# Reordering TensorE's transposes and VectorE's copies inside a software-pipelined two-layer decoder

### What does this kernel compute?

```python
x = _layernorm(x + self_attention_16_heads(x))               # norm 0 (step_a, before the part changed here)
x = _layernorm(x + softmax(x @ ctx.T * scale + mask) @ ctx)  # norm 1: tile t
x = _layernorm(x + fp8_round(clip(x / s_in)) * s_in @ w_dq.T + bias)        # norm 3: tile c
q, k, v = (gelu(x @ W1 + b1) @ W2 + b2 for each of q, k, v)
x = _layernorm(x + layernorm((q @ k.T / scale * tril) @ v) * ln_w + ln_b)   # norms 4 and 5: tile c
x = _layernorm(x + softmax((x @ Wq + bq) @ (ctx @ Wk + bk).T * scale) @ (ctx @ Wv + bv))  # norm 6: tile d, x
logits = x @ wg.T + bg; weights = softmax(top 2 of 8)
out = sum_e (silu(x @ Wgate[e].T) * (x @ Wup[e].T)) @ Wdown[e].T * weights[:, e]
x = _layernorm(x + out)
```

### Which lines change?

On TensorE the transposes of the expert weights in steps 0 to 2 move behind the value matmuls and the transpose of X3; the transpose of X3 moves ahead of the first third of the second attention's scores; the matmuls with w1 move ahead of the second third. On VectorE the first `normal` moves ahead of `copy_probabilities`, and the copy of the context's second piece, which stood ahead of both in steps 0 and 1, stands behind the first two parts of `quantise` in every step.

```diff
@@ TensorE, fused(s)
-                if 0 <= s < 3:
-                    for n in range(3 * s, min(3 * s + 3, EX)):
-                        moe(n)
                 if s == T + 1:
...
                         values_of(YS, x, third)
                     if s == T + 2:
                         counting(3)
+                if live(c):
+                    pe.wait_ge(CS["x3"], c + 1)
+                    if live(d):
+                        pe.wait_ge(YS["qT"], 2 * d + 2)
+                    nc.tensor.transpose(P_X3T, X3, ident).then_inc(CS["xt"], 1)
+                if 0 <= s < 3:
+                    for n in range(3 * s, min(3 * s + 3, EX)):
+                        moe(n)
                 if live(d) and s <= T:
                     pe.wait_ge(XS["max"], min(t + 1, T))
                     pe.wait_ge(YS["qT"], 2 * d + 2)
                     wait(pe, YS["p"], d)
                     scores(YS, q2T, d, 0)
                 if live(c):
-                    pe.wait_ge(CS["x3"], c + 1)
-                    if live(d):
-                        pe.wait_ge(YS["qT"], 2 * d + 2)
-                    nc.tensor.transpose(P_X3T, X3, ident).then_inc(CS["xt"], 1)
-                if live(d) and s <= T:
-                    scores(YS, q2T, d, 1)
-                if live(c):
                     pe.wait_ge(CS["xT"], c + 1)
                     for n in range(3):
                         m = nc.tensor.matmul(P_H[:, 128 * n:128 * (n + 1)], w1[:, n, :], X3T, start=True, stop=True)
                     m.then_inc(CS["h"], 1)
+                if live(d) and s <= T:
+                    scores(YS, q2T, d, 1)
@@ VectorE, fused(s)
-                if live(t + 1) and 0 <= s < 2:
-                    copy_context(t + 1, 1)
+                if live(t):
+                    normal(1, X[:, t, :], res[:, 0, :], t, XS["x"])
                 if live(d):
                     copy_probabilities(YS, d, (XS["pv"], min(t + 1, T)))
-                if live(t):
-                    normal(1, X[:, t, :], res[:, 0, :], t, XS["x"])
                 if live(c):
                     wait(dve, CS["lw"], c)
                     normal(4, y4, P_AV, c, CS["ao"])
                 if live(t):
                     quantise(t, range(0, 2))
-                if live(t) and live(t + 1) and s >= 2:
+                if live(t) and live(t + 1):
                     copy_context(t + 1, 1)
```

### What does the profiler show before the change?

One profiled execution on the slowest core, in us unless ns is written; L12 is line 12 of the kernel. 1 busy time (PEld: TensorE's weight loads), 2 busy tenths in 40 slices (PEclk: granted clock), 3 DMA queues, 4 the chain that ended last, 5 costly groups with the idle time before them and its releaser, 6 DMA issues.

```text
span 651.8 us, 15073 instructions
## 1 busy us (share of the span) xinstructions
PE 567.7 (87%) x5237; PEld 432.5 (66%) x5238; DVE 403.5 (62%) x1249; ACT 353.0 (54%) x709; POOL 186.7 (29%) x354
## 2 busy tenths in 40 slices
PE   4899896888999999999999999999777589999930
PEld 2566564664776677667766676767446489999930
DVE  3799973345665676777667876668536535445535
ACT  2566552455576557646765666566322646666503
POOL 3033222012221222123323223332341414443432
PEclk9999987989999999999999999999759989999985
DMA  3599951110264246514642563250234111111132
GB/s 95 168 285 300 213 141 49 46 31 21 49 143 119 65 103 143 119 50 126 153 107 70 126 152 96 62 145 10 64 92 138 37 30 51 45 48 45 49 120 83
DMA packets 30727, 64.93 MB, mean 100 GB/s; under 512 B 5556, under 2 KB 16572, under 8 KB 30668
## 3 DMA queue, kind: packets, MB, share of 16 engines
q1 hardware_dynamic: 28244, 59.61, 35.9%
q0 software_dynamic: 2144, 4.43, 2.5%
q10 hardware_dynamic: 280, 0.11, 0.1%
HBM read 50.36 MB, written 13.78 MB: 98 GB/s over the span
## 4 chain that ended last, share of the span: by engine, by line
PE 65%; DVE 14%; issue 8%; DMA 6%; POOL 3%; ACT 3%; SPq 1%; POOLq 0%; DVEq 0%; ACTq 0%
PE ps L643 11%; PE ps L629 11%; PE ps L858 9%; PE ps L624 6%; PE ps L617 5%; PE ps L865 5%; DMA t<-in_x 4%; PE ps L578 2%; PE ps L558 2%; PE ps L751 2%; PE ps L530 2%; DVE ctxT L1160 1%; POOL rstd L446 1%; DVE st L1141 1%; PE ps L719 1%
## 5 line engine op out<-in xcount | busy, mean ns | idle before, releaser
L446 POOL TENSOR_TENSOR rstd<-vare,minus_half 128x1 f32<-128x1 f32 x80 | 44.1, 552 | 242.7 <-DVE vare L1148 241.8
L629 PE MATMUL ps<-ctxT,t 128*64 128x500 f32 x384 | 100.0, 614 | 2.2 <-DVE ctxT L1160 1.5
L643 PE MATMUL ps<-ring,PT 125*64 125x128 f32 x1536 | 94.4, 277 | 0.0
L643 PEld LDWEIGHTS ps<-ring,PT 125*64 125x64 f32 x1536 | 84.7, 139 | 3.4 <-issue 1.2
L858 PE MATMUL ps<-ctxT 128*128 128x128 f32 x560 | 70.8, 281 | 0.0
L858 PEld LDWEIGHTS ps<-ctxT 128*128 128x128 f32 x560 | 67.0, 196 | 0.4
L624 PEld LDWEIGHTS ps<-kc,P 128*125 128x125 f32 x384 | 47.2, 194 | 19.9 <-issue 16.1
L929 ACT ACTIVATE PT<-ps 125x512 f32<-125x512 f32 x64 | 37.9, 594 | 40.4 <-PE ps L624 40.4
L624 PE MATMUL ps<-kc,P 128*125 128x128 f32 x384 | 56.0, 292 | 3.4 <-ACT P L984 2.3
L1047 ACT ACTIVATE ctxT<-ring 128x512 f32 x70 | 40.1, 621 | 34.4 <-PE ps L858 31.9
L617 PE MATMUL ps<-kc,ring 125*128 125x125 f32 x384 | 53.3, 284 | 1.0 <-DVE ctxT L1160 0.5
(11 more groups left out here) (235 smaller groups left out, 1087.5 us busy)
## 6 DMA issues: line engine op xcount, KB each, us to landing
ring<-in_ctx SPq DMA_DIRECT2D x16, 1344.0 KB
P<-mask_scaled SPq DMA_DIRECT2D x32, 375.0 KB, 5.7
routed<-zeros SPq DMA_DIRECT2D x4, 1950.0 KB, 14.3
ring<-in_ctx SPq DMA_DIRECT2D x16, 156.0 KB
ctxT<-routed SPq DMA_DIRECT2D x35, 65.0 KB, 1.8
wdown<-in_L_ffn_Wdown SPq DMA_DIRECT2D x4, 512.0 KB, 4.1
ring<-expert_out SPq DMA_DIRECT2D x3, 512.0 KB
t<-in_x SPq DMA_DIRECT2D x28, 28.0 KB
```

Of the source, the lines that this page charges most:

```text
L446: nc.gpsimd.tensor_tensor(rstd[:, v:v + 1], vare[:, v:v + 1], minus_half[:], ALU.pow).then_inc(LN[k]["rs"], 1)
L629: m = nc.tensor.matmul(ps[HALF * b:HALF * (b + 1), third, 0:4 * SP], q[:, HALF * b:HALF * (b + 1)], ctxT[:, t % RINGT, b, 4 * SP * third:4 ...
L643: m = nc.tensor.matmul(acc[HALF * b:HALF * (b + 1), :], PT[0:SP, c, HALF * b:HALF * (b + 1)], ctx_in[t % RING][0:SP, SC * b + c, :], start ...
```

### What were the times without the change?

| what | before |
|---|---|
| median of 3 runs | 655.83 us (653.73 to 656.88) |
| profiled execution | 653.73 us, span 651.8 us |
| PE busy in the span | 567.7 us, 87% |
| DVE, ACT, POOL busy | 403.5, 353.0, 186.7 us |
| PE busy from 196 to 216 us | 20.00 of 20.00 us |
| PE busy from 334 to 343.5, and from 343.5 to 352.1 us | 9.50 of 9.50, and 8.58 of 8.60 us |
| PE busy from 120 to 142 us (around step 1) | 16.82 of 22.00 us |
| the chain that ended last, by engine | PE 65%, DVE 14%, issue 8%, DMA 6% |

### What happened to the run time?

Run time went up by 3.6%.

The changed kernel took 678.03 us (median of 4 runs, 676.04 to 680.94) against 654.78 us before in the same rounds: a ratio of 1.0356, 95% interval 1.0324 to 1.0389, or 23.25 us more. The profiled execution took 676.99 us with a span of 675.1 us. Forecast were 672 us, 662 to 680.

A forecast was written before the change was run, and what follows sets the result against it. The prediction took TensorE as the limit in the pipelined middle, with steady steps of 21.69 us and no idle time. Its terms, 9 + 5 + 2.5 = 16.5 us of loss, gave 672 us, between 662 and 680.

The forecast's parts named there:

- The wait for X3 in the steady steps: Steps 3 to 15: TensorE stands about 0.7 us for VectorE's X3 in each of thirteen steps, 9 us.
- The forecast's rival: Earlier X3 transpose starts table load and Gelu 0.3 us sooner, repaying the wait; kernel near 651 us; chance of faster 0.06.
- The first two steps with X3: Down weights' transposes behind X3 delay ScalarE's exponential: step 1 up to 3.7 us, step 2 about 2.5; 5 us with slack.
- The normalisation ahead of VectorE's probability copy: Steady steps: quantisation chain about 0.25 us later, TensorE's second context transpose about 0.5; counted 0.2 us in thirteen steps, 2.5 us.

### Why was the prediction right on the direction and short on the size?

The kernel became 23.25 us slower (654.78 to 678.03 us); forecast were 16.5 us more, 672 us, between 662 and 680. In the traces, 22.05 us of the loss lie in steps 0 to 14 of the pipeline, and there are two main causes. In the steady steps TensorE now comes to the transpose of X3 before VectorE has written X3 and stands idle for it, with everything of its own order held up behind: about 0.73 us in a step, 8.3 us in the twelve steps 3 to 14. In steps 1 and 2 the transposes of the expert weights now stand behind that wait: ScalarE copies them before its exponential, so that the exponential and the matmuls with w1 behind it come later, and TensorE, idle meanwhile, runs longer at its lower clock. These two steps lost 11.12 us, the largest part.

- **The wait for X3 in the steady steps (forecast: about 0.7 us in each of thirteen, 9 us) was right.** With only that move made, a steady step went from 21.69 to 22.42 us, 0.73 us, and the transpose started 3.40 us after the first value matmul where its forerunner had started after 2.67 us. Over the twelve steps 3 to 14 this run lost 8.26 us: 0.72 to 0.74 us in ten of them, 0.58 and 0.38 us in steps 7 and 11, which were longer before. TensorE had hardly any idle time in such a step before, so nothing gave the wait back. The forecast's rival, an earlier start of the Gelu that would repay the wait and end near 651 us, did not come true: with the whole change the Gelu did start sooner, 6.25 instead of 6.48 us after the masked maximum that each step has on VectorE, but the wait stayed in the length of the step.

- **The first two steps with X3 (forecast: up to 3.7 us and about 2.5 us, with slack 5 us for both) was the term mis-sized: they lost 11.12 us.** With TensorE's new order in steps 0 to 2 alone they lost 10.51 us. The order was read rightly: in step 1 the expert weights started 4.09 us after the step's maximum instead of 0.20 us, and ScalarE's exponential, behind the copies of these weights, 7.22 instead of 2.29 us. X3's own transpose came no later (3.93 us after the maximum in both kernels), and with X3 moved ahead but the weights at their old place step 1 took 20.41 us against 20.40 us before: the place of the weights is the cause there.

  The sum left out the clock. After TensorE's 3.56 us without work its granted clock stood at 0.53 from 141.5 to 146.5 us and 0.50 to 150 us, so that twelve transposes took 2.60 instead of 1.47 us and six w1 matmuls 1.65 instead of 0.94 us; both lie on the chain to the next step. With throwaway transposes in the waits the clock stayed at 1.00, and the two steps got 3.33 + 1.54 = 4.87 us shorter, though their order was that of the change. Not all of this is new, as step 1 of the kernel before had a stretch at 0.51 as well (from 141.0 to 144.5 us), which cost it 1.39 us against the run with the filled waits (7.58 against 6.19 us from w1 to the residual sum). So the 11.12 us are 7.39 us of order (w1 3.43 us later in step 1, step 2 longer by 3.96 us, both read at full clock), 4.87 - 1.39 = 3.48 us of clock, and 0.25 us of VectorE's context copy in step 1. Against 5 us, the forecast missed 2.39 us of the order, 1.2 of them by its slack and the rest in step 2, whose 2.5 us it had not worked out from a row; 3.48 us of the clock; and the copy. The page "TensorE: Matmul & The Clock Gate" of the Trainium skill, § Part 1: The HAM clock gate, says that "the default state is throttled, and activity releases the throttle"; these rows agree: 0.50 behind the idle time, 1.00 with the waits filled.

- **The normalisation ahead of VectorE's probability copy (forecast: 0.2 us in thirteen steps, 2.5 us) was too large, and left out one copy.** With VectorE's order alone a steady step grew from 21.69 to 21.82 us, and steps 3 to 14 together by 1.50 us. In a steady step VectorE does three rows without a break in both kernels, two normalisations with the copy ahead of them before and between them now: 0.86 us from the first start to the last (345.26 to 346.12 us before, 365.20 to 366.06 us after). So the second normalisation stood behind VectorE's own rows, and not, as the forecast read it, behind its rstd. After the change this stretch opens with the normalisation that needs the first rstd, and starts 0.59 instead of 0.45 us after GpSimd's row begins: the chain lost 0.14 us and not 0.25. TensorE's wait for the probability copy was 0.27 us, not 0.5, and with VectorE's order alone 0.20 of 0.26 us took the place of a later wait. Left out was the copy of the second context piece, which in steps 0 and 1 now comes after the quantisation's first half: TensorE waits 1.60 us for it in step 0, and that step lost 1.18 us; in step 1 it cost 0.25 us. The timed runs put all of VectorE's part at 0.3 us, at most 2.2.

The terms together: 8.3 + 11.1 + 1.2 + 1.5 = 22.1 us, against 22.05 us from the traces of steps 0 to 14 and 16.5 us forecast; the 11.1 us are read from the change itself, the others from runs of a part. The times add up less well: the wait for X3 alone, VectorE's order alone and steps 0 to 2 alone took 8.54, 0.32 and 8.65 us more than the kernel before, 17.5 us in all against 23.25 us. The trace of the kernel before is that of an execution of 653.73 us, while its runs went from 653.38 to 658.45 us; how much of the gap is this scatter, and how much comes only from the parts together, stays open. The total stayed inside the range, 2 us below its upper end, although the term of 5 us missed by 6.1 us; that the range held this is in part luck.

### What carries over to other kernels?

An engine with a fixed order pays for a wait with everything behind it, so an instruction whose input comes late belongs behind work that is ready; read from the trace when the input is written (the end of the producer's row) and when the consumer would come to it, and the difference is the price per step if that engine has no slack. Where such a wait is some microseconds of TensorE, price the matmuls after it at both levels of its clock. Work without a deadline on its own engine, such as the transposing of weights here, is best kept where it fills a wait; and before it is moved, look at what another engine does with its result, as here ScalarE's exponential stood behind the copies of these weights.

### What did the runs show of the hardware that was not expected?

Throwaway work paid: 40 extra transposes in step 1 and 44 in step 2 made the kernel 3.6 us faster than the change without them (674.44 us, 671.43 to 675.31, against 678.03 us, 676.04 to 680.94), since TensorE's granted clock stayed at 1.00 in these steps instead of 0.80 and 0.87. And the lower clock did not come at one place in the code: with the same new order of TensorE in steps 1 and 2, the means were 0.80 and 0.87 in the changed kernel and 0.86 and 0.82 with VectorE's old order, and the losses of the two steps were 5.62 and 5.50 us there, 3.74 and 6.77 us here, while their sum moved by only 0.6 us. Each is one execution, so whether the kernel or the execution makes this difference is not shown.
